# Cross-attention: reciprocals of the softmax sums computed compact on VectorE and spread over the heads' columns by GpSimd

## The diff under test

`c_r` takes the reciprocals of both tiles in one instruction, one element for each head (`rsc`, 128 x 2 x 8). A new stage `c_re` stands before each `c_rb` in the order; in it GpSimd copies each element into its head's 16 columns of `rs`, with a broadcast operand, and releases the transposes of `c_rb`. GpSimd waits with it for the earlier transposes that read `rs`; VectorE waits for the copy before to have read `rsc`. The second `c_re` of a batch stands behind `c_oh.0`.

```diff
@@ CROSS_ORDER
-    f_rt.12~ c_rb.0~ f_rt.13~ f_rt.14~ f_gu.3~ c_p.3.0~ c_p.3.1~ f_rt.15~ c_r.1~ f_rt.16~ f_gu.4~ f_rt.17~ f_rt.18~
-    f_rt.19~ f_gv.3~ c_q.0~ f_gv.4~ f_gu.5~ c_q.1~ c_o.1~ c_oh.0~ c_rb.1~ f_h.0~ f_cb.0~ f_hh.0~ f_gv.5~ c_ng c_v~
+    f_rt.12~ c_re.0~ c_rb.0~ f_rt.13~ f_rt.14~ f_gu.3~ c_p.3.0~ c_p.3.1~ f_rt.15~ c_r.1~ f_rt.16~ f_gu.4~ f_rt.17~ f_rt.18~
+    f_rt.19~ f_gv.3~ c_q.0~ f_gv.4~ f_gu.5~ c_q.1~ c_o.1~ c_oh.0~ c_re.1~ c_rb.1~ f_h.0~ f_cb.0~ f_hh.0~ f_gv.5~ c_ng c_v~
@@ tiles and semaphores
-        sm = sb("sm", [P, T, HX])
+        sm, rsc = sb("sm", [P, T, HX]), sb("rsc", [P, T, HPT])
-        ox_ready = sem("ox_ready")
+        ox_ready, rsc_ready = sem("ox_ready"), sem("rsc_ready")
@@ GpSimd
+                elif kind == "c_re":
+                    f, = a
+                    pool.wait_ge(rsc_ready, k * CT + f + 1)
+                    if k or f:
+                        fc.wait_full(pool, ("c_rb",) + divmod(k * CT + f - 1, CT))
+
+                    nc.gpsimd.tensor_copy(rs.rearrange("p t (h d) -> p t h d", d=DX),
+                                          rsc[:, :, :].unsqueeze(3).broadcast_to([P, T, HPT, DX])).then_inc(rs_ready, 1)
@@ VectorE, c_r
                     if k or f:
-                        fc.wait_full(dve, ("c_rb",) + divmod(k * CT + f - 1, CT))
-                    for t in range(T):
-
-                        ins = nc.vector.reciprocal(rs[:, t, :].rearrange("p (h d) -> p h d", d=DX),
-                                                   sm[:, t, f * HPT:(f + 1) * HPT].unsqueeze(2)
-                                                   .broadcast_to([P, HPT, DX]))
-                    ins.then_inc(rs_ready, 1)
+
+                        dve.wait_ge(rs_ready, k * CT + f)
+                    nc.vector.reciprocal(rsc[:, :, :], sm[:, :, f * HPT:(f + 1) * HPT]).then_inc(rsc_ready, 1)
```

## The computation

```python
logits = jnp.einsum('bhqd,bhkd->bhqk', q, k) / jnp.sqrt(jnp.asarray(dh, q.dtype))
neg = (1.0 - mask.astype(q.dtype)) * -1000000000.0
logits = logits + neg[:, None, :, :]
attn = jax.nn.softmax(logits, axis=-1)
attn = attn * group_prob[:, None, :, :]
out = jnp.einsum('bhqk,bhkd->bhqd', attn, v)
out = out.transpose(0, 2, 1, 3).reshape(query.shape[0], -1, H * dh)
return out @ wo_k + wo_b
```

## Where the time went without the edit

| | |
|---|---|
| time, median of 3 (lowest to highest) | 434.74 us (433.85 to 435.56) |
| profiled execution, its own time | 437.3 us |
| its span on the slowest core (3) | 435.4 us |
| PE busy | 390.2 us (90%) |
| DVE busy | 354.1 us (81%) |
| ACT busy | 296.1 us (68%) |
| POOL busy | 225.2 us (52%) |

### One profiled run, no edit

The page is one execution under the profiler, slowest core; times in us unless marked ns, Lnnn a source line. Parts: engine busy times, 40 slices in busy tenths (PEclk is TensorE's granted clock), DMA queues, the critical chain, the costliest instruction groups (busy, mean ns, idle before and its releaser), DMA issues. The chain is left out here.

```text
span 435.4 us, 10002 instructions; the slowest of 8 cores (426.3 to 435.4 us)
## 1 busy us (share of the span) xinstructions
PE 390.2 (90%) x3008; PEld 347.5 (80%) x3008; DVE 354.1 (81%) x1412; ACT 296.1 (68%) x964; POOL 225.2 (52%) x373
## 2 busy tenths in 40 slices
PE   0598789999999999999999967859999999998897
PEld 0497778889988899888987856649879978887896
DVE  2769998997779975789876679786999999988683
ACT  2665699969889698896999829544654747463132
POOL 2067298866769666586798763422035206204204
PEclk9999999999999999999999989686999999998999
DMA  7932000020000200000200030010000000100000
GB/s 185 296 112 53 23 1 2 2 75 0 2 2 1 75 3 2 2 1 2 53 0 3 2 123 22 23 35 4 10 24 14 31 19 2 36 2 2 24 2 24
DMA packets 9851, 14.05 MB, mean 32 GB/s; under 512 B 3976, under 2 KB 7496, under 8 KB 9672
## 3 DMA queue, kind: packets, MB, share of 16 engines
q1 hardware_dynamic: 9800, 13.43, 10.9%
HBM read 11.64 MB, written 1.05 MB: 29 GB/s over the span
## 5 line engine op out<-in xcount | busy, mean ns | idle before, releaser
L381 POOL TENSOR_TENSOR s_sm<-s_sm,s_rinv 128x512 f32<-128x512 f32 x64 | 66.1, 1061 | 14.9 <-DVE s_rinv L815 14.9
L561 ACT ACTIVATE s_sm<-s_sm,s_nm 128x256 f32<-128x256 f32 x128 | 63.9, 522 | 1.7 <-DVE s_nm L806 1.6
L1401 ACT ACTIVATE w_raw<-w_raw,x_nmx 128x120 f32<-128x120 f32 x128 | 48.7, 383 | 8.6 <-DVE x_nmx L1634 8.4
L806 DVE CUSTOM_DVE_ANT_0 s_sm<-s_ps,s_mb 128x256 f32<-128x256 f32 x128 | 47.2, 418 | 5.1 <-PE s_ps L849 2.3
L1774 PE MATMUL x_ps<-x_x2th,wh 128*128 128x256 f32 (+1 forms) x136 | 40.1, 295 | 1.5 <-DVE x_x2tl L1504 1.5
L1318 POOL TENSOR_TENSOR x_oxl<-x_x2n_norm,x_oxh 128x256 fp32r<-128x256 f32 x8 | 6.0, 753 | 67.9 <-ACT x_oxh L1420 67.8
L575 ACT ACTIVATE s_pt<-s_ps 128x512 f32<-128x512 f32 x64 | 37.2, 606 | 5.3 <-PE s_ps L1037 5.0
L849 PE MATMUL s_ps<-s_kt,s_qt 128*128 128x256 f32 x256 | 37.1, 288 | 1.7 <-DVE s_va L791 1.7
L1774 PE MATMUL x_ps<-x_x2tl,wh 128*128 128x256 f32 (+1 forms) x136 | 38.4, 283 | 0.0
L1774 PE MATMUL x_ps<-x_x2th,wl 128*128 128x256 f32 (+1 forms) x136 | 38.4, 282 | 0.0
L1037 PE MATMUL s_ps<-idn,s_sm 128*128 128x128 f32 x256 | 36.9, 276 | 0.7 <-POOL s_sm L381 0.7
(11 more groups left out here) (231 smaller groups left out, 1357.3 us busy)
## 6 DMA issues: line engine op xcount, KB each, us to landing
w_raw<-in_w SPq DMA_DIRECT2D x8, 385.0 KB, 4.6
s_sm<-in_w SPq DMA_DIRECT2D x4, 512.0 KB, 10.0
s_pt<-in_w SPq DMA_DIRECT2D x2, 512.0 KB, 10.7
s_g1t<-in_w SPq DMA_DIRECT2D x2, 512.0 KB, 11.7
w_raw<-in_w SPq DMA_DIRECT2D x1, 1024.0 KB, 7.3
x<-in_x SPq DMA_DIRECT2D x1, 768.0 KB, 14.0
x_kbd<-front_r SPq DMA_DIRECT2D x48, 15.0 KB, 1.8
out_dram<-x_ob SPq DMA_DIRECT2D x3, 256.0 KB, 2.1
```

The costliest lines, as they stand in the source:

```text
L381: nc.gpsimd.tensor_tensor(two, two, rinv[:, u % DEEP, 2 * j:2 * j + 2].unsqueeze(2) .broadcast_to([P, 2, L]), ALU.mult).then_inc(pr_ready[ ...
L561: ins = nc.scalar.activation(sm[:, u % DEEP, h, :], sm[:, u % DEEP, h, :], ACT.Exp, bias=nm[:, u % DEEP, h:h + 1], scale=-1.0, accum_out=r ...
L806: ins = nc.vector.tensor_tensor_reduce(out=sm[:, u % DEEP, h, :], in0=fb.bank(s)[:, i * L:(i + 1) * L], in1=mb[:, t, :], scale=-SCALE, sca ...
L1401: ins = nc.scalar.activation(lm[:, t, h, :], lm[:, t, h, :], ACT.Exp, bias=nmx[:, t, h:h + 1], scale=-1.0, accum_out=sm[:, t, h:h + 1])
```

## Expected

VectorE was taken to run nearly back to back, TensorE close behind, with the chain of waits through the reciprocals. Terms of -5.6 + 2.2 + 3 x 1.3 gave +0.5 us, so 435.0 us, range 430.5 to 438.5.

## Measured

| | before | after |
|---|---|---|
| time, median | 435.15 us (4 runs, 433.85 to 436.47) | 441.02 us (4 runs, 439.92 to 441.48) |
| time, median, run again beside the experiments | 435.44 us (7 runs, 433.77 to 437.02) | |
| profiled execution: slowest core's span | 435.4 us | 437.9 us |
| median span of its 8 cores | 429.5 us | 434.2 us |
| DVE busy / POOL busy, slowest core | 354.1 / 225.2 us | 342.7 / 228.0 us |

What follows compares the result with a forecast made beforehand.

Steps and rivals of the forecast that it cites:

- the saving: Reciprocals on VectorE: each pair falls from 1.67 to 0.2 us, about 1.5 us eight times, 12 us of work.
- The wait at the second pair: Second pair: the copy queues behind GpSimd's low half, so TensorE's transposes come about 2.8 us later.
- the loss of 1.3 us: Second pair: VectorE's first hidden product slips from 321.92 to about 323.2, instead of a gain of 1.5 us.
- the first pair's gain: First pair of each batch, on the chain with GpSimd idle: 1.4 us gained a batch, 5.6 us in all.
- The prediction's way to a faster kernel: Stall mostly hidden before key blocks land, 5.6 us stay almost whole, about 430 us; faster by over 0.5%: chance 0.27.
- The sum: Whole kernel: -5.6 for first pairs, +2.2 for batch 0's second, 3 x 1.3 for the others, +0.5 us.
- +2.2 for the second: Batch 0's second pair: low half waits for query work, transposes slip from 281.63 to near 283.8, losing 2.2 us.
- The forecast of no change: Whole kernel: 435.0 us predicted; time within 0.5% given chance 0.43, slower 0.30.

## Afterwards

### Why the prediction was wrong

**Main cause.** The second copy of each batch was queued on GpSimd behind the low half of the attention output (oxl). That low half is released late, by a rounding on ScalarE, while TensorE already wanted the copy. TensorE stood idle 1.4 to 2.2 us at each second pair, and on 17 of 24 occasions in batches 1 to 3 its granted clock fell behind the idle time. With that copy alone moved up to right behind its reciprocal, nothing else changed, the kernel took 427.77 us in place of 441.02: 13.2 us. The reverse agrees: with the old full-width reciprocals and no copy, and only TensorE's transposes made to wait for the low half, the kernel went from 435.44 to 449.84 us.

**Right: the saving.** The prediction put the compact reciprocal at 0.2 us, 1.5 us saved for each of eight pairs, 12 us in all. The compact one measured 0.243 us (it writes 16 elements a partition, not the 32 that the prediction names) and VectorE's busy time fell by 11.4 us. With both copies moved to where GpSimd is free, the kernel took 423.96 us, 11.5 less than before. That the two numbers nearly agree is in part chance: by batches, the median core of the profiled executions got back 8.3 us of the 11.4 (1.6, 2.2, 2.2 and 2.3), and the time of the slowest core holds differences between cores as well. With the first pair alone compact, batches 1 to 3 became 1.2 to 1.4 us shorter each, where 1.4 was predicted.

**The wait at the second pair: right as a mechanism, its net size by two errors that cancel.** It was predicted that the copy would come behind the low half, that TensorE's transposes and the routing transposes behind them would slip, and that the loss of 1.3 us would cancel the first pair's gain, so that batches 1 to 3 change by -0.1 us each. On the cores whose clock did not fall, batch 1 went from 39.66 to 39.55 us (5 cores), batch 2 from 37.35 to 37.28 and batch 3 from 50.7 to 50.3 (1 core each). The steps were each too large. The wait was to turn a gain of 1.5 us into a loss of 1.3, a swing of 2.8. Batch 1 took 38.30 us with the first pair alone compact, 37.40 with both compact and the second copy early, and 39.55 as changed: a gain of 0.9 us, a swing of 2.15 and a loss of 1.25. The swing is how much later TensorE started: its second transposes began 11.56 us into batch 1 with the second copy early and 13.69 us as changed, 2.1 us later. VectorE's first hidden product, at which the prediction read the loss, was only 0.5 us later than with the first pair alone compact (14.07 to 14.61 us into the batch), not 1.3. The copy was estimated at 0.7 us and took 0.40. The prediction's way to a faster kernel, that most of the stall stays hidden before the key blocks land, did not come about either: batches 1 to 3 grew by 1.9 to 2.2 us against the kernel with the second copy early, as much as TensorE's transposes were late.

**Missed: the clock.** The sum had no term for TensorE's clock. Before, the granted clock is 1.00 in nearly every stretch after 300 us (2 falls on 8 cores to 415 us); after the change there are 17, each within 1.4 us of the end of a wait of about 2 us in which TensorE did nothing. TensorE's clock falls to 1.2 GHz, half of its 2.4. The Trainium skill, "TensorE: Matmul & The Clock Gate", Part 1: The HAM clock gate, says that a monitor sets the ratio by how busy the array has been recently, with only those two levels; by that rule the trace agrees, since the kernels without the waits at the second pairs have no fall from 300 to 415 us. The price of a fall comes from cores of one execution that differ in it and, as far as the records show, in little else: batch 1 takes 41.1 us with and 39.55 without, batch 2 38.4 to 39.0 and 37.3, batch 3 51.9 and 50.3, so 1.1 to 1.7 us. The kernel before agrees with 1.5: its batch 3 takes 52.2 us on the two cores with a fall and 50.7 on the others. Batch 2 had one on 7 of 8 cores, batch 3 on 7, batch 1 on 3. That is about 1.1 + 1.2 us in the median core, and more in a core that has all three; the time is that of the slowest. Why one core has a fall behind a wait and another has none behind an equal one stays open.

**Missed: batch 0.** The prediction counted a gain of 1.4 us at the first pair of every batch because GpSimd is idle there. In batch 0 it is not: when the reciprocals were done it was 0.6 us into a split of the down weights that takes 4.54 us, and TensorE waited 2.58 us for the copy. Batch 0 was predicted at +0.8 us (-1.4 for the first pair, +2.2 for the second) and became 3.4 us longer (31.1 to 34.5). With the first pair alone compact it took 32.7, so about +1.6 belongs to the first pair and +1.8 to the second. With the first copy moved ahead of that split the kernel gained another 3.8 us (427.77 to 423.96). The split stands in GpSimd's queue of the kernel before as well; the prediction took what holds for batches 1 to 3 for all four. These figures are rougher than those of the later batches, since the clock is below full speed there in every kernel: from 262 to 300 us it is 0.78 to 0.96 on the 8 cores before, 0.82 to 0.91 after and 0.87 to 0.91 with both copies moved, and before, batch 0 takes from 30.1 to 34.8 us by core.

**The sum.** Predicted: +0.8 in batch 0 and -0.1 in each of the others, +0.5 us. In the median core: +3.4 in batch 0, -0.1, +1.1 and +1.2 in the others, -0.7 ahead of batch 0, near the +4.7 us of the whole core (429.5 to 434.2; medians do not add exactly). The timed kernel lost 5.9 us (435.15 to 441.02), since the slowest core counts. The forecast of no change, with the upper bound at 438.5 us, failed by these two terms: the first pair's gain in batch 0, which was a loss, and the clock, which was put at nothing.

**Left open.** How much of the 13.2 us is idle time and how much the clock is read from cores of one execution, not isolated: no run had the waits without the falls. By those readings a fall costs 1.1 to 1.7 us, and the waits by themselves 1.7 us (batch 0, 34.5 against 32.8 with the second copy moved), 2.1 (batch 1), 2.2 (batch 2) and 1.9 (batch 3), each against the kernel with the second copy moved up: about 8 us of waits and, in the median core, 2.3 us of clock.

### What to carry to other kernels

Moving a step to an idle engine is paid for at its place in that engine's in-order queue, not by its duration: here 0.40 us of copy cost up to 2.6 us of TensorE's time, and with both copies some stages earlier the kernel took 11.5 us less than before the change, not 5.9 more. Before placing it, look up for each repetition, the first one too, what stands ahead of it in the queue, when that is released, and when the consumer wants it. On a kernel whose TensorE is nearly always busy, a new idle stretch of 2 us also has a clock term, which here cost 1.1 to 1.7 us beside waits of about 2 us.

### What was unexpected of the hardware

- A float32 reciprocal on VectorE takes 0.916 us for 128 elements a partition, 0.243 us for 16 and 0.165 us for 2: (0.916 - 0.243) / 112 = 6.0 ns an element. A product of 256 elements from PSUM takes 0.41 us, 1.6 ns an element, so a reciprocal costs about four times as much for each element written, and spreading with a broadcast operand pays it for every copy. The Trainium skill, "VectorE: DVE Perf Modes", Walkthrough: the 8-slice pipeline in each mode, says that the reciprocal is an iterative division with a repeat count of 8; that the slope here is several times that of a product agrees with the direction of it.
- GpSimd's copy of 256 elements with a broadcast source took 0.40 us, less than its 0.74 us for a subtraction of two operands of that size.
- With only TensorE's order of waiting changed, its waits of 3.4 to 3.9 us had a clock fall with them on every core in every batch from 1 to 3 (24 of 24). The waits of about 2 us in the changed kernel had one on 17 of 24 occasions, and waits of 0.6 us in batch 3 of the kernel before on 2 of 8.
